# Squares by TensorE and 59 second counts by ScalarE in the top-k search

## What was changed

Every group from 1 to 59 has its second count on ScalarE (43 did before). The signs' unused output is written as int8 into two halves of the old buffer, in turn, so that a sign waits for the one two places before it. The second sign moves from the end of the iteration to behind the second first sign, and the copies of the counts move up. The layer norm's squares are no longer made by ScalarE: TensorE multiplies each 128x128 block of x with itself and adds up, and VectorE takes the diagonal by a product with the identity and a reduction. The steps at a batch's end stand behind later masks, and the copying of the first 64 columns waits for less of them. The load of x stays.

```diff
@@ -146,11 +146,17 @@
 
 def by_act(g):
 
-    return 1 <= g < NQ - 4 and not (25 <= g + 1 <= 56 and g % 2 == 0)
+    return 1 <= g < NQ - 4
 
 
 ACT_B = [g for g in range(NQ) if by_act(g)]
 ACT_NO = {g: k for k, g in enumerate(ACT_B)}
+
+
+SIGNS = []
+for _i in range(NQ):
+    SIGNS += [(_i, 0), (_i, 1)] + ([(_i, "b")] if by_act(_i - 1) else []) + [(_i, 2), (_i, 3)]
+SIGN_NO = {_s: _k for _k, _s in enumerate(SIGNS)}
 
 
 def front(i):
@@ -248,7 +254,9 @@
     for i in range(3):
         Mb.append(at(o, [CM], BF16))
         o += 3232
-    scr = at(o, [CM], BF16); o += 3232
+    signs = at(o, [3232], mybir.dt.int8)
+    scr = [signs[:, 1616 * y:1616 * y + CM] for y in range(2)]
+    o += 3232
     cand = [at(o + 4 * KB * y, [NT, C]) for y in range(2)]
     o += 8 * KB
     lsq = at(o, [HT])
@@ -459,7 +467,7 @@
                 h, xt_ = (n - 6) // 3 // NT, (n - 6) // 3 % NT
                 e.dma_start(XN[:, h, xt_, :], xT[:, h, xt_, :]).then_inc(d_x[h], 16)
             if n == RID_TILE:
-                e.wait_ge(ln0_sqsum, 2 * NT)
+                e.wait_ge(set_up, 3)
                 e.dma_start(rif, rn).then_inc(d_const, 16)
 
     def mask_vector(e, i, kind, u, bound):
@@ -542,21 +549,29 @@
 
 
 
-    LN0_SUM, LN0_MEAN, LN0_SUB, LN0_VAR = (15, 30), (23, 39), (24, 40), (43, 58)
+    LN0_SUM, LN0_MEAN, LN0_SUB, LN0_VAR = (15, 31), (23, 39), (24, 40), (42, 58)
     RID_TILE = 236
     ln0_rs, ln0_sums = [Rs, Mn], [ps[7], ps[6]]
     ln0_inv = [sc[:, 40 + 4 * h:44 + 4 * h] for h in range(2)]
 
     def ln0_vector(e, i):
         for h in range(2):
-            x, j = XN[:, h, :, :], (i - LN0_SUB[h]) // 2
-            if LN0_SUB[h] <= i < LN0_SUB[h] + 16 and (i - LN0_SUB[h]) % 2 == 0:
+            x, d = XN[:, h, :, :], i - LN0_SUB[h]
+            if 0 <= d < 16 and d % 4 < 2:
+                j = 2 * (d // 4) + d % 4
                 e.wait_ge(ln0_mean, h + 1)
                 e.tensor_tensor(x[:, 2 * j:2 * j + 2, :], x[:, 2 * j:2 * j + 2, :], bc(Mn[:, :], 2),
                                 ALU.subtract).then_inc(ln0_sub, 1)
-            if i == LN0_VAR[h] + 1:
-                e.wait_ge(ln0_turned, 2 * h + 1)
-                e.tensor_scalar(ln0_inv[h], ln0_sums[h][:, 0:4], 1.0 / L, EPS, ALU.mult, ALU.add).then_inc(ln0_var, 1)
+            if i == LN0_VAR[h]:
+                products = ln0_rs[h][:, :].rearrange("p (c n) -> p c n", n=128)
+                e.wait_ge(ln0_sqsum, h + 1)
+                e.wait_ge(ln0_sub, 8 * h + 8)
+                e.tensor_tensor(products, ln0_sums[h][:, :].rearrange("p (c n) -> p c n", n=128),
+                                ident.rearrange("p (a n) -> p a n", a=1).to_broadcast([128, 4, 128]), ALU.mult).then_inc(ln0_var, 1)
+                e.wait_ge(ln0_var, 4 * h + 1)
+                e.tensor_reduce(ln0_inv[h], products, AX.X, ALU.add).then_inc(ln0_var, 1)
+                e.wait_ge(ln0_var, 4 * h + 2)
+                e.tensor_scalar(ln0_inv[h], ln0_inv[h], 1.0 / L, EPS, ALU.mult, ALU.add).then_inc(ln0_var, 1)
             if i == LN0_VAR[h] + 2:
                 e.wait_ge(ln0_std, h + 1)
                 e.reciprocal(ln0_inv[h], ln0_inv[h]).then_inc(ln0_var, 1)
@@ -568,28 +583,15 @@
                 if h:
                     e.wait_ge(ln0_sub, 8 * h)
                 e.activation(Mn[:, :], ln0_sums[h][:, :], ACT.Copy, scale=1.0 / L).then_inc(ln0_mean, 1)
-            t = i - LN0_SUB[h] - 1
-            if 0 <= t < NT:
-                e.wait_ge(ln0_sub, 8 * h + t // 2 + 1)
-                if 16 * h + t:
-                    e.wait_ge(ln0_sqsum, 16 * h + t)
-                else:
-                    e.wait_ge(set_up, 3)
-                e.activation(lsq[:, :], XN[:, h, t, :], ACT.Square).then_inc(ln0_sq, 1)
-            if i == LN0_VAR[h]:
-                e.wait_ge(ln0_sqsum, 16 * h + 16)
-                if h:
-                    e.wait_ge(ln0_sub, 16)
-                e.activation(ln0_rs[h][:, :], ln0_sums[h][:, :], ACT.Copy).then_inc(ln0_flat, 1)
             if i == LN0_VAR[h] + 1:
-                e.wait_ge(ln0_var, 2 * h + 1)
+                e.wait_ge(ln0_var, 4 * h + 3)
                 e.activation(ln0_inv[h], ln0_inv[h], ACT.Sqrt).then_inc(ln0_std, 1)
             if i == LN0_VAR[h] + 2:
-                e.wait_ge(ln0_var, 2 * h + 2)
+                e.wait_ge(ln0_var, 4 * h + 4)
                 for c in range(4):
                     e.activation(ln0_rs[h][:, 128 * c:128 * c + 128], ident, ACT.Copy, scale=ln0_inv[h][:, c:c + 1]).then_inc(ln0_flat, 1)
             if i == LN0_VAR[h] + 3:
-                e.wait_ge(ln0_turned, 2 * h + 2)
+                e.wait_ge(ln0_turned, h + 1)
                 e.activation(ln0_rs[h][:, :], ln0_sums[h][:, :], ACT.Copy).then_inc(ln0_rstd, 1)
 
     def ln0_tensor(e, i, u):
@@ -600,18 +602,17 @@
                 m = e.matmul(ln0_sums[h][:, :], ones, XN[:, h, t, :], start=(t == 0), stop=(t == NT - 1))
                 if t == NT - 1:
                     m.then_inc(ln0_total, 1)
-            t = i - LN0_SUB[h] - 2
-            if 0 <= t < NT and u == 0:
-                e.wait_ge(ln0_mean, h + 1)
-                e.wait_ge(ln0_sq, 16 * h + t + 1)
-                e.matmul(ln0_sums[h][:, :], ones, lsq[:, :], start=(t == 0), stop=(t == NT - 1)).then_inc(ln0_sqsum, 1)
-            if i == LN0_VAR[h] + 1 and u == 0:
-                e.wait_ge(ln0_flat, 5 * h + 1)
-                for c in range(4):
-                    m = e.matmul(ln0_sums[h][:, c:c + 1], ln0_rs[h][:, 128 * c:128 * c + 128], ident[:, 0:1], start=True, stop=True)
-                m.then_inc(ln0_turned, 1)
+            t = i - LN0_SUB[h] - 1
+            if 0 <= t < NT:
+                if u == 0:
+                    e.wait_ge(ln0_mean, h + 1)
+                    e.wait_ge(ln0_sub, 8 * h + t // 2 + 1)
+                x = XN[:, h, t, 128 * u:128 * u + 128]
+                m = e.matmul(ln0_sums[h][:, 128 * u:128 * u + 128], x, x, start=(t == 0 and u == 0), stop=(t == NT - 1 and u == 3))
+                if t == NT - 1 and u == 3:
+                    m.then_inc(ln0_sqsum, 1)
             if i == LN0_VAR[h] + 3 and u == 0:
-                e.wait_ge(ln0_flat, 5 * h + 5)
+                e.wait_ge(ln0_flat, 4 * h + 4)
                 e.matmul(ln0_sums[h][:, :], ones, ln0_rs[h][:, :], start=True, stop=True).then_inc(ln0_turned, 1)
 
 
@@ -629,7 +630,8 @@
             def maxima(i, half):
                 b, t0 = tile_of(4 * i)
                 if half == 0 and b >= 2 and t0 == 0:
-                    e.wait_ge(fin, NF * (b - 1))
+                    e.wait_ge(fin, NF * (b - 2) + 7)
+                    e.wait_ge(tied, 4 * (b - 1))
                     e.wait_ge(kept, 2 * (b - 1))
                 for u in (2 * half, 2 * half + 1):
                     landed(e, 4 * i + u)
@@ -664,10 +666,8 @@
                 e.wait_ge(b_dec, c + 1)
                 if by_act(c):
                     e.wait_ge(b3_dec, ACT_NO[c] + 1)
-                end_batch([] if first_steps else [7])
                 w = insB[:, 4 * c:4 * c + 4]
                 e.copy_predicated(vc[:, :, 0], w, vc[:, :, 2]).then_inc(b_set, 1)
-                end_batch([] if first_steps else [8, 9])
                 e.wait_ge(b_set, c + 1)
             if i == 0 or i == 1:
                 maxima(i, 1)
@@ -683,28 +683,36 @@
                     maxima(i, 1)
                 if 1 <= i < NQ - 1 and k == len(todo) - (1 if i == 1 else 2):
                     maxima(i + 1, 0)
-                if first_steps and k - first < 5:
-                    end_batch([2 + k - first])
+                if first_steps and k >= 4:
+                    end_batch({4: [2], 5: [3, 4], 6: [5, 6]}.get(k, []))
+                if not first_steps and k in (3, 4, 5):
+                    end_batch([k + 4])
                 if k == 4:
                     ln0_vector(e, i)
+
+    def sign_order(e, i, u):
+
+        k = SIGN_NO[i, u]
+        if k >= 2:
+            before_i, before_u = SIGNS[k - 2]
+            if before_u == "b":
+                e.wait_ge(b_signed, ACT_NO[before_i - 1] + 1)
+            else:
+                e.wait_ge(signed, 4 * before_i + before_u + 1)
+        return scr[k % 2]
 
     def sign_scalar(e, i, u):
         n = 4 * i + u
         b, t = tile_of(n)
         e.wait_ge(maxed, 4 * i + 2 * (u // 2) + 2)
-        if n:
-            e.wait_ge(signed, n)
-        if u == 0 and by_act(i - 2):
-            e.wait_ge(b_signed, ACT_NO[i - 2] + 1)
-        e.activation(scr[:, :], ring[n % NR][:, :], ACT.Sign, bias=v8[:, b % 2, t, 3:4], scale=-SHRINK,
+        e.activation(sign_order(e, i, u), ring[n % NR][:, :], ACT.Sign, bias=v8[:, b % 2, t, 3:4], scale=-SHRINK,
                      accum_out=cntA[:, n:n + 1]).then_inc(signed, 1)
 
     def sign_b_scalar(e, g):
         n = 4 * g + 3
         b, t = tile_of(n)
         e.wait_ge(a_set, g + 1)
-        e.wait_ge(signed, 4 * g + 8)
-        e.activation(scr[:, :], ring[n % NR][:, :], ACT.Sign, bias=v8[:, b % 2, t, 1:2], scale=-SHRINK,
```

(20 more changed lines are left out.)

## The computation

```python
k = 38                                        # of the C = 64 channels of x
_, topk_idx = jax.lax.top_k(cm, k)            # cm: (16, 2048, 1601), the context, over its 1601 columns
mask = jnp.zeros((B, L, C), x.dtype).at[b_idx, l_idx, topk_idx].set(1.0)   # indices from C on are dropped
...
x = x + xattn(layernorm(x), ctx_4096, ...)    # layernorm over the 2048 features: mean, then mean of squares
x = x + attention(layernorm(x), ...)
x = x + experts(layernorm(x), ...)
```

## The kernel as it stood

| | before |
|---|---|
| time, median of 3 | 2209.62 us (2208.42 to 2211.2) |
| profiled execution, time / span | 2207.18 / 2205.1 us |
| TensorE matmul busy | 1906.6 us, 86% |
| VectorE busy | 1316.0 us, 60% |
| ScalarE busy | 1124.4 us, 51% |
| GpSimd busy | 1031.7 us, 47% |

### One profiled run, no edit

How to read it: one execution, slowest core, us unless ns; L and a number is a source line. 1 busy time by engine, 2 the same in 40 slices (tenths; PEclk the granted TensorE clock), 3 DMA queues, 4 the chain that set the end, 5 groups by cost and what they waited for, 6 DMA issues and landing times. The chain is left out here.

```text
span 2205.1 us, 37992 instructions
## 1 busy us (share of the span) xinstructions
PE 1906.6 (86%) x14353; PEld 1536.9 (70%) x14353; DVE 1316.0 (60%) x2097; ACT 1124.4 (51%) x2527; POOL 1031.7 (47%) x911
## 2 busy tenths in 40 slices
PE   4677788777751738999999999999999999999999
PEld 4666666655650237788878888888878888888887
DVE  5999999999999988834445601244455326631111
ACT  7999999998955665433333422233323323422221
POOL 2222333333227604756655546556645445544554
PEclk9999999999985869999999999999999999999999
DMA  9999999999922015522245443222254355334443
GB/s 387 397 384 387 354 332 336 328 332 321 347 100 92 19 58 169 171 86 84 84 133 181 138 142 101 87 87 82 89 189 143 115 173 181 126 120 139 149 139 110
DMA packets 158390, 407.58 MB, mean 185 GB/s; under 512 B 15616, under 2 KB 44544, under 8 KB 156544
## 3 DMA queue, kind: packets, MB, share of 16 engines
q1 hardware_dynamic: 157920, 403.52, 52.0%
q0 software_dynamic: 288, 1.64, 0.2%
HBM read 379.93 MB, written 25.17 MB: 184 GB/s over the span
## 5 line engine op out<-in xcount | busy, mean ns | idle before, releaser
L1408 POOL TENSOR_TENSOR t<-t,t 128x512 fp32r<-128x512 f32 (+1 forms) x488 | 657.7, 1360 | 651.8 <-ACT t L1401 579.9
L1965 PE MATMUL ps<-t,t 128*128 128x512 f32 x1856 | 734.6, 396 | 11.9 <-POOL t L1408 6.5
L1967 PE MATMUL ps<-t,t 128*128 128x512 f32 x1856 | 723.7, 390 | 0.0
L1966 PE MATMUL ps<-t,t 128*128 128x512 f32 x1856 | 723.1, 390 | 0.0
L1401 ACT ACTIVATE t<-t 128x512 fp32r<-128x512 f32 (+1 forms) x488 | 293.8, 609 | 691.7 <-PE ps L1967 385.5
L786 PE MATMUL ps<-t,t 128*128 128x128 bf16 (+1 forms) x6097 | 417.7, 225 | 177.7 <-DVE t L471 169.4
L786 PEld LDWEIGHTS ps<-t,t 128*128 128x128 bf16 x6097 | 368.3, 102 | 263.8 <-DVE t L471 221.5
L471 DVE TENSOR_SCALAR t<-t,t 128x1601 bf16<-128x1601 f32 x469 | 480.0, 1053 | 10.3 <-PE ps L786 5.7
L699 ACT ACTIVATE t<-t,t 128x1601 bf16<-128x1601 f32 x256 | 417.0, 1629 | 33.0 <-DVE t L636 29.4
L1965 PEld LDWEIGHTS ps<-t,t 128*128 128x128 f32 x1856 | 348.5, 188 | 90.3 <-POOL t L1408 10.5
L1967 PEld LDWEIGHTS ps<-t,t 128*128 128x128 f32 x1856 | 348.4, 188 | 73.9
(11 more groups left out here) (240 smaller groups left out, 1761.4 us busy)
## 6 DMA issues: line engine op xcount, KB each, us to landing
t<-ctxT SPq DMA_DIRECT2D x256, 800.5 KB, 6.9
t<-wqkv SPq DMA_DIRECT2D x192, 256.0 KB, 3.1
t<-wo SPq DMA_DIRECT2D x128, 256.0 KB, 4.5
t<-wb SPq DMA_DIRECT2D x128, 256.0 KB, 3.4
t<-xT SPq DMA_DIRECT2D x48, 256.0 KB, 6.9
t<-x1d SPq DMA_DIRECT2D x32, 256.0 KB, 4.8
x2d<-t SPq DMA_DIRECT2D x32, 256.0 KB, 2.0
t<-x2d SPq DMA_DIRECT2D x8, 1024.0 KB, 6.2
```

Source lines behind the costliest of these rows:

```text
L1408: e.tensor_tensor(wlo[r][:, 0:nk, :], raw[r][:, 0:nk, :], wh[r][:, 0:nk, :].bitcast(F32), ALU.subtract).then_inc(w_lo, 1)
L1965: e.matmul(bank[:, :], wh[r][:, q, :], xl, start=(kt == 0), stop=False)
L1966: e.matmul(bank[:, :], wlo[r][:, q, :], xh, start=False, stop=False)
L1967: m = e.matmul(bank[:, :], wh[r][:, q, :], xh, start=False, stop=(c == NCH[p] - 1 and q == nk - 1))
```

## On the chip

The edit saved 1.1% of the run time.

The changed kernel takes 2185.27 us (median of 4 runs, 2185.16 to 2189.53), against 2210.41 us for the kernel before in the same comparison. The ratio is 0.9891 with a 95% interval of 0.9874 to 0.9908, so about 24 us are gained, twice what was forecast. The profiled execution took 2185.3 us, its span is 2183.2 us, against 2205.1 us before.

The account below looks back on a forecast made before the run. VectorE was taken to pace the search's later stretch, DMA and ScalarE the early one. A gain of 16 us, less about 3 for VectorE's additions and 1 to 2 for waits, gave about 12: 2198 us, range 2188 to 2208.

Parts of the forecast that it names:

- its largest term: Search iterations 25 to 56: moving masks off VectorE and squares off ScalarE cuts the period from 9.9 to about 9.4 us: 16 us.
- The DMA engines are full, so there is little to win: Early search, while x loads: DMA share 0.99, ScalarE 98% busy, second counts already on ScalarE, so little gain; no figure given.
- less if the two output halves spare it: Iterations 25 to 56: ScalarE needs at most 9.2 us busy of 9.4, less without waiting for the sign just before; unsized.
- 1 to 2 us for waits that move: Between the search and the kernel's end: the search's gain reaches the end, less 1 to 2 us for shifted waits.
- VectorE's additions: Two new products and reductions on VectorE for the squares, estimated at 0.65 us for each of four, about 3 us lost.
- The strongest way to the other side: Second sign waits 0.2 us for VectorE's exchange in 59 iterations: costs 12 us, gain lost, 2222 us; slower given 0.08.

## Afterwards

### Why the prediction was wrong

The forecast was 2198 us, a gain of 12; the kernel took 2185.27 us, a gain of 24 to 25. Its direction and its largest term were right, and it missed because it gave three parts of the change no price: the batch ends' new order, the second output half, and the new order of ScalarE's work in the late iterations. An iteration of the search handles four tiles. It has four first signs on ScalarE, one for each tile, from iteration 2 to 60 now also a second sign there, and masks that VectorE writes and TensorE counts. The middle is iterations 25 to 56. By stretch the forecast was nothing early, about 14.5 us in the middle and a loss of about 3 us late; the two traces show gains of 2.5, 17.1 and 2.4 us.

**The main cause, as forecast.** The middle of the search was paced by VectorE, and 16 masks of 1.05 us left it while ScalarE was relieved of the squares. The forecast gave that 16 us. With the 16 masks alone put back into the changed kernel it took 2199.22 us in place of 2185.27, 14 us more, and these iterations took 316.0 us in place of 302.5. The two halves of the exchange need each other: the same 16 counts moved in the kernel before, and nothing else, gave 2214.18 us against 2210.51, because ScalarE was then busy 309 of 320 us and VectorE waited. With the squares alone back on ScalarE the changed kernel took 2197.65 us. The effects overlap and must not be added up: undone one at a time, the masks, the squares, the batch ends' order and the second output half cost 14, 12, 5 to 8 and 6 us, 37 to 40 in all, against 24 gained.

**The batch ends' order, priced at nothing.** At each batch's end VectorE has extra steps that turn counts into the mask of the batch. The forecast treated the moved steps as the same work on the same engine, at most a wait that moves. Put back alone they cost 5 to 8 us, and moved alone in the kernel before they gain 5.4 us (2203.91 against 2209.33, ratio 0.9974, 0.9964 to 0.9985). In their old place they held back the next mask. In iteration 27 TensorE stood idle for 1.94 us, its granted clock fell from 1.00 to 0.50, the next count took 1.52 us in place of 0.87, and VectorE waited 1.0 us for a free mask buffer. Of the eight batch ends in the middle of the kernel before, all with such a pause, the four with a fall of the clock took 11.5 to 11.8 us, the four without 10.6 to 10.7. ScalarE's wait for late maxima, 0.7 us in iterations 27 and 43 alike, cost nothing where the clock stayed. So the traces put the loss down to the clock; no run changed the clock by itself. In the kernel before 24 of 294 stretches of 2 us had a clock under 0.75; with these steps moved alone 11 had, in the changed kernel 7. By the Trainium skill, page TensorE: Matmul & The Clock Gate, part 1, the throttled state is the default and activity releases it. The trace agrees in that the clock fell within these pauses or up to 1.1 us behind them, but it did so at only four of the eight pauses of 1.88 to 1.94 us.

**"The DMA engines are full, so there is little to win" early on.** This step failed. The share of 0.99 was read as a limit. But the traces show 2.2 us won between iterations 1 and 24, and in the window from 100 to 200 us the share went to 1.01 and the rate rose from 384 to 395 GB/s. What gave way was ScalarE: with the signs' output in one buffer again, so that each sign waits for the one just before it, an early iteration without a batch end took 9.28 us in place of 9.08 (9.21 before the change), and the kernel 2191.43 us in place of 2185.27. The forecast named this wait for the middle ("less if the two output halves spare it"), but added nothing for it. In the middle it is worth 2.6 us (305.1 and 302.5 us without and with the second half). As much came there above the 14.5 us forecast, though the effects overlap.

**The late stretch.** The forecast took off 1 to 2 us for waits that move, and half of VectorE's additions fall here. It gained 2 us instead: iteration 61 alone took 12.2 us before and 9.1 after, and the iterations around it gave about 1 us back. Before, ScalarE's copy of the third count stood behind a second sign of 1.63 us and the four copies of the layer norm's diagonal, 1.27 us; VectorE waited 1.81 us for it. TensorE meanwhile stood idle for 2.41 us, its clock fell to 0.50 just behind that, and VectorE waited 1.08 us more for a mask buffer. Now the layer norm's work stands behind the copy. With only the batch ends moved, the first wait was still there (1.69 us), the clock stayed up and the iteration took 10.9 us. This is read from single traces, and no run isolates the new place of the copy.

**VectorE's additions.** They were forecast at 3 us, one product and one reduction for each of two halves of x. A product takes 0.68 us and a reduction 0.69, 2.7 us in all, so the estimate held.

**The strongest way to the other side** was that ScalarE would wait, ahead of the second sign, for VectorE's exchange of the thresholds. In the changed kernel's trace none of the 59 second signs waits for anything: ScalarE has no idle time ahead of them. The sign takes 1.63 us with bytes as output and 1.62 with bf16. The Trainium skill, page ScalarE: Activation LUTs, section What ACT_TABLE_LOAD costs, has 280 ns plus 0.833 ns a column for an operation with a bias of one value a partition: an estimate of 1.61 us for 1601 columns. The trace agrees within 2%.

**What stays open.** No run moved the masks and the squares together and nothing else, and none changed only the place of the second sign and of the count copies.

### What to carry to other kernels

Where two engines are each over 90% busy, as VectorE and ScalarE here, moving work from one to the other pays only with room made on the receiver, so price the pair and not the parts: alone, the counts' move cost 4 us. In a chain of producer and consumer engines, the place of a long side step can matter even on the engine that sets the pace: here 5 to 8 us. Put it behind enough queued work that the consumer doesn't run dry, above all where the consumer is TensorE, whose clock fell in four of eight such pauses. A DMA share near 1 doesn't show that DMA sets the pace (here the rate rose from 384 to 395 GB/s at such a share): look for which engine's own order gives the period.

### What the runs showed of the hardware

- In iteration 27 of the kernel before, TensorE came out of a pause of 1.94 us at half clock and stayed there for about 3 us; in iteration 43 it came out of a pause of the same length at full clock. The fall made the iteration about 1 us longer.
- With the squares on TensorE (two records of 315 ns on average for each 128x128 block), the search behind 240 us has 2 stretches of 2 us with a clock under 0.75; with them back on ScalarE it has 13. These are single traces.
- A wait for the ScalarE operation just before costs 0.20 us between two signs (1.82 and 1.62 us from start to start), although both run on the same engine in order. In 59 iterations it cost the kernel 6.2 us.
- DMA at a share of 1.01 moved 395 GB/s where at 0.99 it had moved 384.
